# Making the adjacency mask on VectorE instead of GpSimd in a graph-attention kernel

## What was changed

GpSimd no longer turns adj into a float mask, and the two `kept` buffers are gone. VectorE reads adj itself: one operation for each batch of the pair compares it with zero and multiplies alpha by the outcome. Relu, which was in those two operations, follows as one operation on both batches. The next load into an `adj_in` buffer waits for VectorE's second product instead of GpSimd's mask.

```diff
@@ SyncE
                     if there(r, k):
-                        sp.wait_ge(kept_done, q + 1)
+                        sp.wait_ge(edges_done, q + 1)
                     sp.dma_start(adj_in[k % 2][:, :, :], adjt[q + 2, :, :, :]).then_inc(adj_loaded[k % 2], 16)
@@ VectorE
-            def keep(b, alpha, t):
-                return nc.vector.scalar_tensor_tensor(out=masked[:, b, :], in0=alpha, scalar=0.0, in1=kept[t][:, b, :],
-                                                      op0=ALU.max, op1=ALU.mult)
+            def keep_edges(b, alpha, t):
+
+                return nc.vector.scalar_tensor_tensor(out=masked[:, b, :], in0=adj_in[t][:, b, :], scalar=0.0, in1=alpha,
+                                                      op0=ALU.not_equal, op1=ALU.mult)
 
             def mask_first(r, k):
                 q, s = r * 4 + k, k % 2
                 dve.wait_ge(v_c11_hi, q + 1)
-                dve.wait_ge(kept_done, q + 1)
+                dve.wait_ge(adj_loaded[s], (r * 2 + k // 2 + 1) * 16)
                 if there(r, k - 1):
                     dve.wait_ge(exp_done, q)
-                keep(0, alpha_cols(v_a, s), s)
+                keep_edges(0, alpha_cols(v_a, s), s)
...
                 dve.wait_ge(alpha_added, q + 1)
-                keep(1, masked[:, 1, :], s).then_inc(masked_done, 1)
+                keep_edges(1, masked[:, 1, :], s).then_inc(edges_done, 1)
+                dve.wait_ge(edges_done, q + 1)
+                nc.vector.tensor_scalar(masked[:, :, :], masked[:, :, :], 0.0, None, ALU.max).then_inc(masked_done, 1)
@@ GpSimd
-            def edges_here(r, k):
-                q, s = r * 4 + k, k % 2
-                pool.wait_ge(adj_loaded[s], (r * 2 + k // 2 + 1) * 16)
-                if there(r, k - 2):
-                    pool.wait_ge(masked_done, q - 1)
-
-            def keep(r, k):
-
-                s = k % 2
-                nc.gpsimd.tensor_scalar(kept[s][:, :, :], adj_in[s][:, :, :], 0.0, 0.0, ALU.is_equal, ALU.is_equal
-                                        ).then_inc(kept_done, 1)
...
             def half(r, k):
                 j = k % 2
-                if there(r, k):
-                    edges_here(r, k)
                 if j == 1 and there(r, k + 1):
                     y_diff(r, k + 1)
                 if j == 0 and there(r, k):
                     y_lo_c12(r, k + 1)
-                if there(r, k):
-                    keep(r, k)
```

More of the change, by code:

```diff
@@ L83, in graph_attention_layernorm @@
         adj_in = [sb(f"adj_in{s}", [P, 2, nodes], I32) for s in range(2)]
-        kept = [sb(f"kept{s}", [P, 2, nodes]) for s in range(2)]
         alpha_part = sb("alpha_part", [P, nodes])
@@ L137, in graph_attention_layernorm @@
         y_d_second, y_dc21_lo = sem("y_d_second"), sem("y_dc21_lo")
-        alpha_added, masked_done, max_done, inv_done, p_lo_done = (
-            sem("alpha_added"), sem("masked_done"), sem("max_done"), sem("inv_done"), sem("p_lo_done"))
+        alpha_added, edges_done, masked_done, max_done, inv_done, p_lo_done = (
+            sem("alpha_added"), sem("edges_done"), sem("masked_done"), sem("max_done"), sem("inv_done"), sem("p_lo_done"))
         residual_done, mean_done, var_done = sem("residual_done"), sem("mean_done"), sem("var_done")
@@ L144, in graph_attention_layernorm @@
         y_d_first, y_lo_done = sem("y_d_first"), sem("y_lo_done")
-        kept_done, rstd_done, offset_done = sem("kept_done"), sem("rstd_done"), sem("offset_done")
+        rstd_done, offset_done = sem("rstd_done"), sem("offset_done")
         M_PARTS, W_PARTS, WT_PARTS = 7, 3, 2
```

## What the kernel has to compute

```python
output = einsum('bni,io->bno', x, weight)
q = einsum('bni,io->bno', x, wq)
k = einsum('bni,io->bno', x, wk)
alpha = einsum('bno,bmo->bnm', q, k)
alpha = maximum(alpha, 0.0) * (adj != 0)        # adj is int32, one element in eight is 1
alpha = softmax(alpha, axis=1)
x = layernorm(x + einsum('bnm,bmo->bno', alpha, output))
```

## The kernel as it stood

| | before |
|---|---|
| median of 3 runs | 917.88 us (917.45 to 918.62) |
| the profiled execution's own time | 918.02 us |
| its span | 916.2 us |
| TensorE (PE) busy | 853.6 us, 93% |
| VectorE (DVE) busy | 764.7 us, 83% |
| ScalarE (ACT) busy | 638.1 us, 70% |
| GpSimd (POOL) busy | 669.9 us, 73% |
| TensorE's granted clock, mean of the span | 0.985 |

### Profiler output for the unedited kernel

One profiled execution on the slowest core, in us unless ns is written; L12 is line 12 of the kernel. 1 busy time (PEld: TensorE's weight loads), 2 busy tenths in 40 slices (PEclk: granted clock), 3 DMA queues, 4 the chain that ended last, 5 costly groups with the idle time before them and its releaser, 6 DMA issues.

```text
span 916.2 us, 20077 instructions
## 1 busy us (share of the span) xinstructions
PE 853.6 (93%) x5824; PEld 816.2 (89%) x5824; DVE 764.7 (83%) x1850; ACT 638.1 (70%) x1690; POOL 669.9 (73%) x712
## 2 busy tenths in 40 slices
PE   7659999999999999999999999999999999999994
PEld 4659999999999999999999999999999999999983
DVE  6947888888888889888888988888898888888874
ACT  5526667767767876776777677677777767767666
POOL 6676887787788777778877777887777788777531
PEclk9789999999999999999999999999999999999997
DMA  5032434343343343344334334433433444343223
GB/s 206 29 104 81 145 127 131 124 127 120 125 143 126 122 130 120 121 131 143 126 113 139 120 112 140 143 126 104 147 121 103 149 134 135 103 147 124 79 78 114
DMA packets 54569, 112.52 MB, mean 123 GB/s; under 512 B 4240, under 2 KB 12432, under 8 KB 54416
## 3 DMA queue, kind: packets, MB, share of 16 engines
q1 hardware_dynamic: 54256, 111.69, 37.1%
q10 hardware_dynamic: 288, 0.52, 0.2%
HBM read 78.64 MB, written 33.55 MB: 122 GB/s over the span
## 4 chain that ended last, share of the span: by engine, by line
PE 71%; DVE 17%; issue 6%; ACT 2%; POOL 2%; DMA 1%; DVEq 0%; SPq 0%; ACTq 0%; POOLq 0%
PE bank L227 61%; PE bank L353 9%; DVE wy_lo L653 6%; DVE xo_lo L653 4%; DVE vt L656 3%; DVE yt L656 2%; DVE yt L698 1%; DMA wkt_raw<-in_wkt 1%; DVE masked L656 1%; ACT squares L516 1%; POOL xo_lo L919 1%; DMA raw<-in_xt 0%; ACT v_hi L480 0%; DVE masked L738 0%; DVE wkt_raw L849 0%
## 5 line engine op out<-in xcount | busy, mean ns | idle before, releaser
L227 PE MATMUL bank<-xo_hi,m_hi 128*128 128x256 f32 x896 | 253.9, 283 | 20.5 <-DVE m_lo L653 9.1
L227 PE MATMUL bank<-xo_hi,m_lo 128*128 128x256 f32 x896 | 253.6, 283 | 0.0
L227 PE MATMUL bank<-xo_lo,m_hi 128*128 128x256 f32 x896 | 253.5, 283 | 0.0
L227 PE MATMUL bank<-wy_hi,xo_hi 128*128 128x384 f32 x512 | 175.7, 343 | 26.4 <-DVE vt L656 26.1
L919 POOL TENSOR_TENSOR xo_lo<-raw,xo_hi 128x768 fp32r<-128x768 f32 (+1 forms) x124 | 187.7, 1514 | 5.1 <-ACT xo_hi L413 4.3
L227 PEld LDWEIGHTS bank<-xo_hi,m_hi 128*128 128x128 f32 x896 | 170.8, 191 | 22.4 <-issue 9.8
L919 POOL TENSOR_TENSOR wy_lo<-yt,wy_hi 128x384 fp32r<-128x384 f32 (+2 forms) x96 | 116.6, 1215 | 91.2 <-ACT wy_hi L461 66.5
L227 PE MATMUL bank<-wy_hi,xo_lo 128*128 128x384 f32 x512 | 173.5, 339 | 0.0
L227 PE MATMUL bank<-wy_lo,xo_hi 128*128 128x384 f32 x512 | 172.7, 337 | 0.0
L227 PEld LDWEIGHTS bank<-xo_hi,m_lo 128*128 128x128 f32 x896 | 170.4, 190 | 0.0
L227 PEld LDWEIGHTS bank<-xo_lo,m_hi 128*128 128x128 f32 x896 | 170.3, 190 | 0.0
(11 more groups left out here) (92 smaller groups left out, 1975.6 us busy)
## 6 DMA issues: line engine op xcount, KB each, us to landing
raw<-in_xt SPq DMA_DIRECT2D x64, 512.0 KB, 3.3
x_in<-in_x SPq DMA_DIRECT2D x64, 512.0 KB, 4.1
out_y<-x_in SPq DMA_DIRECT2D x64, 512.0 KB, 3.0
adj_in<-in_adjt SPq DMA_DIRECT2D x64, 128.0 KB, 2.1
wqt_raw<-in_wqt SPq DMA_DIRECT2D x4, 256.0 KB, 6.0
w_raw<-in_w SPq DMA_DIRECT2D x1, 1024.0 KB, 10.0
wkt_raw<-in_wkt ACTq DMA_DIRECT2D x2, 256.0 KB, 4.2
wkt_raw<-in_wkt SPq DMA_DIRECT2D x2, 256.0 KB, 7.6
```

Of the source, the lines that this page charges most:

```text
L227: last = nc.tensor.matmul(to, lt[:, c, :], rt[:, c, :], start=opens and c == n == 0, stop=c == 1 and n == 2, skip_group_check=not opens)
```

## Measured

Run time went up by 2.7%.

The changed kernel takes 942.43 us (941.77 to 943.18, 4 runs) against 917.66 us before in the same runs: a ratio of 1.0269 (95% interval 1.0252 to 1.0287), or 24.8 us slower. The profiled execution has a span of 940.0 us.

The account below looks back on a forecast made before the run. TensorE, busy 93% of the span, was taken to set the pace, with its one large wait for VectorE's vt add in odd halves. 917.9 + 9 = 926.9 us; predicted 926.5 us, range 920.5 to 933.5 us.

Parts of the forecast that it names:

- absorb their share: Even halves: the chain stays on TensorE, so VectorE has slack and the longer work there adds nothing.
- 0.3 us for each of 31 odd halves: VectorE's stretch in odd halves: each gets about 0.3 us longer, 31 times, 9 us in all.
- 0.2 to 0.4 us for the relu: New relu over 128x256 in VectorE's stretch: estimated as a plain elementwise operation, nearest row a 0.40 us reduction.
- 0.1 us for its wait: Relu in VectorE's stretch: about 0.1 us more because it must wait for the masking product.
- slide away from GpSimd's: VectorE operations after the relu: shifting away from GpSimd's, they may give a little back; no size given.
- VectorE's two multiplications stay as they are: VectorE's masking, one product per batch of the pair: claimed unchanged by the change.
- GpSimd's relief is worth nothing: Odd half: GpSimd loses its 1.26 us mask but idles until var_eps, so later work starts no earlier; saving about nothing.
- The later adjacency load: Load into adj_in, now later: it has a whole group to arrive; no cost charged.
- The rival: Odd stretch: product falls from 0.70 towards 0.32 us, giving back 0.6 against 0.3 us; over 0.2% faster: chance 0.06.

## Review

### Why the prediction was wrong: the even halves could not absorb their share

**The main cause.** The program goes by halves, one pair of batches each, and an even and an odd half make a group; TensorE, which sets the pace, waits for VectorE once a group, in the odd half. The change adds VectorE work in every half: a relu over 128x256, and in the even halves a masking product that takes 0.80 us instead of 0.35. VectorE had slack for only part of it. Its busy time rose from 23.0 to 24.0 us a group, its waits for TensorE gave back only 0.28 us of that, and the group grew from 26.76 to 27.60 us. Without the relu the changed kernel takes 917.0 us, against 942.4 with it and 918.3 for the kernel before. With the relu in the odd halves only it is 926.3 us, in the even halves only 925.1 us. By ratios to the kernel before: minus 1.5 us for the move of the mask, plus 9.6 for the odd relu, 9.1 for the even one, and 7.4 (give or take about 3) that come only when both are there: 24.6 us, of the measured 24.8. Of the 7.4 us, 2.2 are TensorE's clock: in three of 28 groups it was granted at 1.2 GHz for about 3 us, after a wait of 1.8 us, and in no group with the relu in one kind of half. That the rest comes because both relus draw on the same slack fits the waits below; no run shows it by itself.

**The step that failed.** The prediction charged the relu in the odd halves alone and put the even halves at nothing: they would absorb their share, because the chain that ended last ran through TensorE there. The relu in the even halves alone cost 9.1 us. The chain does not say how much slack the other engine has. A view that bears on it was there. VectorE's waits for TensorE in the kernel before, 100 to 880 us (us in total, times, longest us):

```profile
DVE vt L656 <- PE bank L227: 6.2, 28, 1.0
DVE yt L656 <- PE bank L227: 3.9, 17, 0.3
```

That is 10.1 us, about 0.35 us a group; 89.5 us more went to waits for ScalarE, whose results in turn needed VectorE's, and these were 88.8 us in the changed kernel. There VectorE's even stretch, from the alpha add to the vt add, went from 2.15 to 3.40 us, and its waits for TensorE fell to 1.9 us. The rest of the delay reached the next odd half, where TensorE waits: from the even alpha add to the odd one it took 12.65 us instead of 12.31.

**The odd halves: the sum was right, partly by luck.** I forecast 0.3 us for each of 31 odd halves, 9 us together; the relu in odd halves alone cost 9.6 us. But the terms named, 0.2 to 0.4 us for the relu and 0.1 us for its wait, give 0.3 to 0.5 us, of which 0.3 is the lower end; and the relu lasts 0.72 in the median, since GpSimd's sums hold it up. The operations behind it gave some of that back, so that the stretch grew by 0.28 us. That they might slide away from GpSimd's was foreseen, but not counted. With the even relu there as well, the same odd relu added 0.47 us to the stretch.

**"VectorE's two multiplications stay as they are" was wrong for one of them.** In the even halves the product that reads only SBUF rose from 0.35 to 0.80 us. It used to start when one of GpSimd's sums had 0.17 to 0.25 us left, and now starts at the beginning of the next, as the even half's first product has a wait of 0.19 us that it did not have. With no relu this is absorbed (917.0 us). The relu added to the kernel before, whose product was quick, made 931.7 us, 11 us less than the changed kernel. Of those 11 us, 2.2 are the clock, and about 8 lie between the even and the odd alpha add (12.35 us against 12.65, 28 times), behind the slow product. That the product causes them is an inference: no run changed it alone, and with GpSimd's mask kept it was quick in about half of the even halves while the kernel still took 941.5 us. How much of the 11 us is the product's stays open. So does the wait of 0.19 us: the profile puts it down to ScalarE's v_hi, whose cast had ended 0.21 us before. It is not int32 that makes a product slow: reading a bank it takes 0.29 us with either type.

**That GpSimd's relief is worth nothing held.** With GpSimd making its mask as before, for nobody, the changed kernel took 941.5 us. The later adjacency load cost nothing either, for the kernel without relu has it and takes 917.0 us. The rival, in which lighter GpSimd work frees VectorE's stretch for 908.5 us, did not come about: without the relu the odd stretch was 5.58 us against 5.62. GpSimd's next operation waits for var_eps, VectorE's own result, and its waits for it only grew, from 93.5 us in 59 to 116.5 us in 57.

### What to carry to other kernels

Before calling an added operation absorbed, read how long its engine waits for the engine that sets the pace (here 0.35 us a group) and set the whole addition against that, over the full period of the loop and not half by half. Do not count on idle time that is spent in a round trip with a third engine; here it hardly shrank. Operations in one loop need not add up: each of two relus cost 9 to 10 us alone, and both together 26. For an operation of VectorE in SBUF that runs beside GpSimd, take the disturbed time of a neighbour of the same kind, not that of a reduction or of one that reads a bank. Then look at how much of GpSimd's operation is left when it starts, as a shift of 0.2 us can decide it. Where a change makes waits of the matmul engine longer, read its granted clock group by group too.

### What the runs showed of the hardware

- A relu over 128x256 float32 in SBUF takes 0.29 us undisturbed and 0.72 us in the median beside GpSimd's sums; a reduction over the same elements at the same place takes 0.42 us in each of 64 runs.
- A relu, or a 128x128 product with both inputs in SBUF, that was held up ended 0.14 to 0.16 us behind the end of GpSimd's operation, in all 52 relus and 38 such products of the changed kernel between 120 and 845 us. So the product took 0.32 us with 0.17 us of a sum left, and 0.89 us when it started together with one. With one input in a bank it took 0.28 to 0.29 us always.
- What one operation gains by not being held up, the next can lose: with the reduction in the relu's place VectorE's odd stretch was 6.01 us, against 6.02 us with the relu.
- After waits of 1.8 us TensorE's granted clock fell to 1.2 GHz for about 3 us in three of the changed kernel's groups, at 0.7 us each; in the kernels whose longest wait was 1.0 to 1.5 us it did not.
